# Loading and multiplying the early block of expert rows ahead of the last unit's norm, in a decoder layer with routed experts

### Which function is being tuned?

```python
x = _layernorm(x + attn(x, ...))
x = _layernorm(x + xattn(x, ctx_1024, ...))        # "norm2" in the kernel
# experts
logits = x @ gate_w                                # (2048, 8)
mult, sel = _sparse_mixer_routing(logits)          # two experts and two gates per token
w = sum over the two of mult * (sel == expert)
h = silu(x @ w1[e]) * (x @ w3[e])                  # for every expert e; F = 1024
out = sum over e of (h @ w2[e]) * w[:, e]
x = _layernorm(x + out)
```

### What does the change do?

The load of the early rows goes out after the residual stores of three units instead of after all five. ScalarE, no longer VectorE, takes their high part, ahead of its norm2 applies of the last two units; VectorE takes the low part ahead of the statistics of those units. TensorE turns the rows and multiplies the first half ahead of the ranks of the third batch and of the turns of the last two units. VectorE weighs the early block's result right after `tables_done`, and in the first block the second half is multiplied ahead of the turn of the next rows.

```diff
+        first_rows_high = sem("first_rows_high")
@@ SyncE
-            for u in range(2, len(UNITS)):
-                residual(u)
-
+            residual(2)
             sp.wait_ge(scattered, 16 * 2 * EARLY)
             sp.dma_start(fxg, slots[0:P, :]).then_inc(first_loaded, 16)
+            for u in range(3, len(UNITS)):
+                residual(u)
             sp.wait_ge(scattered, 16 * 2 * LEAD)
@@ ScalarE
             norm2_turned(B - 2)
+            wait_filled(act, "fxT")
+            act.copy(fxTh, ps("fxT")[:, 0:D].rearrange("p (k t) -> p k t", k=KD)).then_inc(first_rows_high, 1)
             for u in range(B - 1, len(UNITS)):
                 norm2_apply(u)
@@ VectorE
             def first_rows():
                 src = ps("fxT")[:, 0:D].rearrange("p (k t) -> p k t", k=KD)
-                wait_filled(dve, "fxT")
-                link(dve.tensor_copy(fxTh, src))
+                dve.wait_ge(first_rows_high, 1)
                 drain("fxT", dve.tensor_tensor(fxTl, src, fxTh.bitcast(F32), ALU.subtract))
@@
             for u in range(B - 1, len(UNITS)):
                 head_weights(u)
+            first_rows()
             for u in range(B - 1, len(UNITS)):
                 norm2_stats(u)
             take_logits(B - 2)
@@
             route_place(B - 2)
-            first_rows()
             for u in range(B - 1, len(UNITS)):
                 take_logits(u)
@@
             note(dve.tensor_copy(tab_n[:, :], ringg[:, 0:4]), tables_done, 1)
+            first_weigh()
@@
             note(dve.tensor_copy(tab_ev[:, :], ringf[:, 0:E + 2]), events_done, 1)
-            first_weigh()
             row_meta(0, 0)
@@ TensorE
             turn_norm2(B - 2)
             logits(B - 2)
+            first_turn()
+            first_up(0)
+            ranks(B - 2)
             turn_norm2(B - 1)
-            ranks(B - 2)
             turn_norm2(B)
-            first_turn()
             for u in range(B - 1, len(UNITS)):
                 logits(u)
-            first_up(0)
             ranks(B - 1)
             first_up(1)
@@
                         up(g, s, 0, slot_at[0])
                         wait_drained(pe, "fy")
+                        up(g, s, 1, slot_at[0])
                         turn_rows(g + 1, 1 - s)
-                        up(g, s, 1, slot_at[0])
                         pe.wait_ge(tables_done, 1)
```

### What did one profiled run look like?

The page is one execution under the profiler, slowest core; times in us unless marked ns, Lnnn a source line. Parts: engine busy times, 40 slices in busy tenths (PEclk is TensorE's granted clock), DMA queues, the critical chain, the costliest instruction groups (busy, mean ns, idle before and its releaser), DMA issues.

```text
span 672.7 us, 13957 instructions
## 1 busy us (share of the span) xinstructions
PE 583.8 (87%) x3500; PEld 454.3 (68%) x3501; DVE 456.2 (68%) x1364; ACT 246.9 (37%) x473; POOL 284.5 (42%) x205
## 2 busy tenths in 40 slices
PE   6999989799698877547998989999999999999840
PEld 2444558588366655446787878888888888888740
DVE  2566487956567778968765857767587686777714
ACT  3555540001676633225123324243422423322304
POOL 7100020002093447647631948539393194841122
PEclk9999999789889969557999999999999999999975
DMA  8999507201300106223377685847677467454327
GB/s 273 329 335 336 181 1 196 56 1 28 160 2 1 34 22 253 75 92 111 67 196 166 155 211 136 232 71 224 150 200 175 93 159 202 93 94 94 63 33 241
DMA packets 75896, 93.19 MB, mean 139 GB/s; under 512 B 15824, under 2 KB 70992, under 8 KB 73040
## 3 DMA queue, kind: packets, MB, share of 16 engines
q1 hardware_dynamic: 63808, 78.81, 40.3%
q0 software_dynamic: 6864, 9.11, 7.5%
q10 hardware_dynamic: 5184, 4.79, 2.9%
HBM read 42.67 MB, written 31.67 MB: 111 GB/s over the span
## 4 chain that ended last, share of the span: by engine, by line
PE 63%; DVE 16%; POOL 6%; ACT 5%; issue 4%; DMA 4%; SPq 1%; ACTq 1%; DVEq 0%; POOLq 0%
PE bank L2305 23%; PE bank L2317 13%; PE bank L1875 8%; PE bank L2034 4%; POOL experts_w L853 2%; DVE region L1331 2%; DVE region L1329 2%; DMA xcol<-xcol 1%; DVE small L1348 1%; PE bank L1925 1%; PE bank L1884 1%; DMA total<-region,rid 1%; PE bank L1891 1%; PE bank L2202 1%; ACT region L1204 1%
## 5 line engine op out<-in xcount | busy, mean ns | idle before, releaser
L2305 PE MATMUL bank<-experts_w,experts_x 128*128 (+1 forms) x864 | 215.3, 399 | 4.2 <-issue 3.8
L2305 PEld LDWEIGHTS bank<-experts_w,experts_x 128*128 128x128 f32 x864 | 157.1, 188 | 38.1 <-issue 5.3
L901 POOL DMA_INDIRECT total<-region,rid x36 | 55.7, 1547 | 135.0 <-DVE region L1814 110.3
L2317 PEld LDWEIGHTS bank<-experts_w 128*128 128x128 f32 x840 | 106.1, 193 | 7.5 <-issue 4.6
L2317 PE MATMUL bank<-experts_w 128*128 x840 | 107.5, 284 | 4.0 <-DVE region L1814 4.0
L1152 ACT ACTIVATE region<-bank 128x512 f32<-128x512 f32 x72 | 42.4, 597 | 128.6 <-PE bank L2305 125.6
L1790 DVE TENSOR_TENSOR xcol<-region,bank 128x512 f32<-128x512 f32 x72 | 49.1, 682 | 38.8 <-ACT region L1152 38.7
L772 POOL TENSOR_TENSOR small<-small 128x4 f32<-128x4 f32 (+5 forms) x19 | 25.0, 1319 | 105.3 <-DVE small L1340 86.6
L1158 ACT CAST experts_w<-bank 128x512 fp32r<-128x512 f32 x70 | 40.6, 588 | 73.5 <-DVE bank L1799 66.4
L1875 PE MATMUL bank<-xcol,region 128*128 128x512 f32 x128 | 59.1, 620 | 7.3 <-DMA xcol<-in_xT 5.7
L881 POOL TENSOR_TENSOR experts_w<-wstage,experts_w 128x2048 f32 x12 | 55.3, 4628 | 13.3 <-ACT experts_w L1167 13.3
(11 more groups left out here) (360 smaller groups left out, 914.6 us busy)
## 6 DMA issues: line engine op xcount, KB each, us to landing
wstage<-in_w_exp SPq DMA_DIRECT2D x18, 1024.0 KB, 5.3
xcol<-xcol SPq DMA_DIRECT2D x140, 128.0 KB
slots<-padrow SPq DMA_DIRECT2D x8, 2210.0 KB, 19.7
wstage<-in_w_exp SPq DMA_DIRECT2D x2, 3072.0 KB, 11.8
region<-slots ACTq DMA_DIRECT2D x36, 130.0 KB, 2.3
xcol<-in_xT SPq DMA_DIRECT2D x4, 512.0 KB, 6.7
xtok<-in_x SPq DMA_DIRECT2D x1, 2048.0 KB, 13.2
region<-in_ctxT SPq DMA_DIRECT2D x1, 2048.0 KB, 8.1
```

The costliest lines, as they stand in the source:

```text
L901: pool.indirect_dma_start(out=total, out_offset=bass.IndirectOffsetOnAxis(ap=rid[:, s:s + 1], axis=0), in_=yout[:, s], in_offset=None, com ...
L2305: mm = pe.matmul(bank[2 * u + m][:, :], (xTh, xTl)[a][:, s, k, :], moving(off, w, m * KD * F + k * F + u * HALF, HALF), start=(k == 0 and ...
L2317: mm = pe.matmul(bank[into][:, 0:D], (high, low)[a][:, u, c, :], moving(off, w, 2 * KD * F + (4 * u + c) * D, D), start=(u == 0 and c == 0 ...
```

### How long did it take before?

| | |
|---|---|
| time, median of 3 runs | 680.21 us (679.26 to 680.53) |
| the profiled execution's own time | 674.18 us |
| its span | 672.7 us |
| TensorE busy | 583.8 us (87% of the span) |
| VectorE busy | 456.2 us (68%) |
| GpSimd busy | 284.5 us (42%) |
| ScalarE busy | 246.9 us (37%) |
| chain that ended last | TensorE 63%, VectorE 16%, GpSimd 6%, ScalarE 5%, issue 4%, DMA 4% |
| TensorE busy in 280 to 300, 300 to 320, 320 to 340 us | 8.84, 15.78, 18.59 us of 20 |
| granted clock there, of full speed | 0.50, 0.70, 1.00 |

### Did it help?

The kernel now needs 0.53% more time.

| | before | after |
|---|---|---|
| median of 20 runs | 679.22 us | 682.37 us |
| lowest to highest | 673.29 to 680.90 us | 678.75 to 689.08 us |
| ratio after to before, 95% interval | | 1.0053 (1.0033 to 1.0073) |
| the profiled execution, its span | 674.18 us, 672.7 us | 682.77 us, 681.2 us |

The changed kernel is 0.53% slower, 3.6 us (679.2 x 0.0053). The first trace of before is of an execution 5 us under its median, that of after is of a typical one, so the 8.5 us between these two spans must not be read as the effect. One run of the changed kernel, 689.08 us, was in a slower state, and the ratio leaves it out.

The account below looks back on a forecast made before the run. No engine full; a serial chain from norm statistics to GpSimd's split of the next expert's weights bounds it. 7.5 - 1.2 - 1.1 - 0.8 - 1 = 3.4 us, less 0.4 for slack: 3 us slower, 683.2 us, range 680.3 to 687.0.

Parts of the forecast that it names:

- the statistics start 7.5 us late: VectorE's norm2 statistics, behind the early rows' low part, start near 295.0 us instead of 287.52: 7.5 us late.
- VectorE's place of the low part is what holds the chain: On VectorE the low part, put ahead of the norm2 statistics, makes them wait for the early rows: 7.5 us.
- what is given back, 1.2, 1.1 and 0.8 us on the way of the last unit: TensorE's wait for the row load goes, 1.2; VectorE's wait for ranks, 1.1; logits at higher clock, 0.8 us.
- late row stores: Ahead of the expert phase: what delays the last row stores delays GpSimd's split of the next expert's weights; no size given.
- the new order at the first blocks, about 1 us: The new order at the first expert blocks gives back about 1 us.
- the strongest way to not slower, that the first blocks absorb the delay: First expert blocks' waits absorb late tables; 4.95 us product leaves TensorE's path: about 678.5 us; faster 0.10, same 0.14.
- 0.4 more taken off: Allowance of 0.4 us for slack behind, taken off the summed loss of 3.4 us.

Follow-up runs that it names:

- second pair of traces: The kernel before and the changed kernel, each traced a second time with no edit: 679.16 us and 683.15 us.

### Why was the prediction right in its time, and where its path missed?

**The outcome.** Forecast were 3 us slower, 683.2 us within 680.3 to 687.0; the changed kernel took 682.37 us against 679.22, ratio 1.0053 (1.0033 to 1.0073).

**The main cause.** The early block's product went ahead of the ranks of the third batch, and VectorE's low part ahead of the statistics. So the third batch's rows were ready for their stores at 303.3 us instead of 297.1, the load that waits for these stores went out at 315.1 us instead of 309.1, and the first ordinary block's rows were turned at 317.6 us instead of 313.2 and split at 325.9 us instead of 315.9. VectorE works in program order and has that split ahead of the tables, so the tables came 10 us late, and with them GpSimd's split of the second expert's weights (333.9 us instead of 326.2) and all blocks. (In a second pair of traces the tables were 3.5 us late.) The Trainium skill, "PSUM — Partial Sum Buffer", section "Engine vs sequencer instructions", calls the queues of ScalarE, VectorE and GpSimd strictly first in, first out; the trace agrees: VectorE's split of the rows waited until 325.91 us, and the table operations behind it began at 326.71 us. Shown by experiments: with the order put back on all engines and the rest of the change kept the kernel took 677.2 us (ratio to before 0.996, 0.9931 to 0.9988, the changed kernel timed beside it 683.15 us); with the early product kept but the third batch's ranks and gates ahead of it, 676.8 us (0.9961, 0.994 to 0.9983); with the order put back and nothing but the third batch's stores started 4.3 us later, 681.0 us (1.004, 1.0014 to 1.0066). So the late stores are shown as the cause of most of the loss; by which way they cost it is in part open, see below.

**Step: the statistics start 7.5 us late.** Right: they started at 294.45 us instead of 287.52, 6.9 us. VectorE idled 6.40 us for it.

**Step: VectorE's place of the low part is what holds the chain.** True of the kernel as built, but not the only hold, and undoing it alone wins nothing. With the statistics put back ahead of the early rows, and TensorE's order left, the kernel still took 682.95 us: VectorE then waited 5.39 us for the ranks behind the 4.98 us of product. The two holds lie side by side. TensorE's alone made the rows ready at 303.4 us in that run; that VectorE's alone does so is read from the changed kernel's trace, where VectorE waited only 0.53 us between the statistics and the rows ready at 303.3 us. The prediction counted the early product as a gain on TensorE and not as a hold of the third batch's ranks. Nor did the product use TensorE's idle stretch: that ended at 293.43 us before and at 292.90 us after, with the arrival of the early rows.

**Step: what is given back, 1.2, 1.1 and 0.8 us on the way of the last unit.** All three came, and those of 1.2 and 0.8 us were sized too small: the logits started 4.6 us late where the turns of their rows started 6.9 us late (2.4 us back where 1.2 were summed for the wait for the early rows; 0.7 us of it is that the first six of these turns took 0.88 us instead of 1.54), they took 1.89 us instead of 3.42 (1.5 us back, 0.8 summed), and VectorE's wait for the ranks, 1.11 us, was gone (1.2 us back up to that instruction). So the last unit's rows were only 1.7 us late (309.59 instead of 307.89), where the sum had 4.4. Here the prediction put the loss on the wrong branch: it summed it for the last unit and named late row stores without a term for them. With the last unit's logits 2.8 us later than before, but the stores early, nothing was lost.

**Step: the new order at the first blocks, about 1 us.** The sum took it from no row. With all of the change but the move, the kernel was 1.5 us faster than before by the medians and 0.4%, 2.7 us, by the ratio, interval 0.8 to 4.7 us. That is the rest of the change together; its parts were not tried one by one, and 1 us for one of them lies within it.

**Step: the strongest way to not slower, that the first blocks absorb the delay.** It did not save the time, but a part of it is seen. From the third block to the last the distance between the first two traces stays within 9.5 to 9.9 us, but for 11.2 and 10.4 us at the sixth and seventh. In the second pair it falls from 3.7 us at the second block to 1.9 us from the tenth on.

**So the time was right partly by offsets:** the move cost about 6 us (683.15 against 677.18 us) where 4.4 were summed for it (7.5 - 1.2 - 1.1 - 0.8), and the rest gave 1.5 to 2.7 us where 1 was counted and 0.4 more taken off. That the sum of a branch that lost 1.7 us came out near the loss of another is luck.

**What stays open.** Part of the move's cost lies in waits that are longer than the work they wait for. ScalarE's second copy waited 6.52, 4.35 and 2.97 us in the three traces with the early product ahead of the ranks, and 4.33 us where only the stores were late, until 317 to 322 us, just ahead of the rows' split. The split then waits too, and by the same lag. ScalarE's copy started 7.7 us behind the recorded end of the TensorE work it needed and VectorE's split 7.6 us behind that of the turn in the first trace of the changed kernel, 3.9 and 4.1 us in its second, 2.5 and 2.5 us with the statistics put back ahead, 7.2 and 6.8 us with only the stores late. So the two waits of a trace look like one lag between what TensorE's records show as done and what the other engines are released by. In the kernel before and with the order put back such waits (3.90 and 4.94 us) ended at 309.7 us, ahead of the last unit's placing, and the later copies started within 0.1 us of TensorE's recorded ends; the first trace of the kernel before had none, nor had the one with the third batch's ranks ahead of the early product. All lie between the first and the last of GpSimd's row stores; what makes them was not found, and one trace a kernel does not show that late stores move them.

How much of the 6 us is the plain delay of the load and how much these waits at a worse place, the traces don't separate. An estimate from the rows: without the lag the split could have started when the turn was recorded as done, 318.3 us in the changed kernel, against 315.9 us in the kernel before without such a wait, so 2.4 us later at the least.

### What carries over to other kernels?

Work moved forward in a queue is ahead of everything behind it: look at what the next instruction would have released, and when. Set the arrival of the early work's inputs against the end of the idle time it is to fill: here the rows came 0.5 us before TensorE's 10.1 us of idleness had ended anyway. Before early work goes in, send off what feeds the longest serial stream behind it, here the ranks of the third batch, ahead of its eight row stores and the last batch's eight, 1.27 us apart. And where two queues both get the early work first, undoing one may show nothing; test the hold on each engine with the other taken away too.

### What did the runs show of the hardware?

- The indirect stores of rows occupy GpSimd 0.96 us each (median of 24 in the kernel before), start 1.27 us apart within a stream, and land 2.4 to 3.1 us after their start. The Trainium skill, "Perfetto Trace Analysis", section "DMA Instruction — SWDGE (GPSIMD)", says that the profiled end of such an instruction is the end of descriptor generation and not of the transfer; the trace agrees: the last early store in the changed kernel is recorded from 288.39 for 0.96 us, and its landing 2.46 us after its start released the load at 290.86 us.
- Two executions of the kernel before differ by 5.0 us of span, 672.7 us without and 677.7 us with a wait of 3.90 us of VectorE for TensorE, in the stretch where GpSimd sends its stores. A single trace of each kernel, one with and one without such a wait, would have told of 8.5 us for a difference of 3.6 us.
- The same 16 small matmuls of the logits took 3.42 us at a granted clock of 0.50 and 1.89 us at 1.00, 2.6 us behind the end of the 4.88 us of early product.
